# A graph network on one core: the message stage spread over five node tiles

## The diff under test

Each link of a tile's chain now sits in its own period: tile n is aggregated, n-1 normalised (inner), n-2 goes through the MLP, n-3 through the outer normalisation, n-4 through the top-k product, n-5 through the top-k search. ACT takes the ReLU of the message rows from PSUM. The variance is no longer copied with epsilon added; ACT's square root adds it as its bias. The outer scale and the residual are folded into two fused operations, and the outer bias is added to `X` in the GCN stage. The transposes back, the inner transposes, the edge transpose and the MLP products have PSUM banks of their own, and the MLP sums four buffers (`GT`).

```diff
-        GT = work[:, 6:8, :]
+        GT = [work[:, 5 + k, :] for k in range(4)]
-        mlp_ps = ps[:, 6, 0:D]
+        back_ps, tv, mlp_ps, edge_t = ps[:, 3, 0:D], ps[:, 5, 0:D], ps[:, 6, 0:D], ps[:, 7, 0:P]
-        tv = ps[:, 7, 0:D]
-        tb = [ps[:, 2 + b, D:2 * D] for b in range(2)]
+        def pipelined(e, depth, body):
+            q0 = NT * (PH_INTER - 1)
+            for n in range(depth):
+                body(n, (q0 + n) // 2, (q0 + n) % 2)
+            with e.Fori(0, (NT - depth) // 2) as j:
+                for c in range(2):
+                    k = q0 + depth + c
+                    body(j * 2 + (depth + c), j + k // 2, k % 2)
+            for n in range(depth + (NT - depth) // 2 * 2, NT + depth):
+                body(n, (q0 + n) // 2, (q0 + n) % 2)
+        def within(n, back):
+            return not isinstance(n, int) or 0 <= n - back < NT
...
 (ScalarE; each step under "if within(n, k)", k the tile's distance)
+            def message_rows(n, par):
+                wait(act, s_agg, n + (NT * 3 + 1 + CR))
+                wait(act, s_inner, n)
+                act.activation(irow, agg[par][:, 0:D], ACT.Relu, scale=msg_back).then_inc(s_aggfree, 1)
+            def outer_deviation(n, k):
+                wait(act, s_varO, n * 2 + (k + 1))
+                act.activation(sd_o, mv_o[:, 1:2], ACT.Sqrt, bias=(eps_inner, eps_outer)[k]).then_inc(s_stdO, 1)
+            def inter(n, h, par):
+                    message_rows(n - 1, 1 - par)
+                    edge_copy(n)
+                    inner_deviation(n - 1)
+                    outer_deviation(n - 3, 0)
+                    mlp(n - 2, 0)
+                    transpose_out(n - 4)
+                    mlp(n - 2, 1)
+                    outer_deviation(n - 3, 1)
+                    take_top(n - 4, par)
+                    mlp(n - 2, 2)
+                    inner_rows(n - 1)
+            pipelined(act, 5, inter)
...
 (VectorE: norm() and the GCN stage)
-                variance(eps)
-                chain(inverse_deviation(k))
+                spread()
+                dve.drain()
+                return scaled(rows_, into, k)
...
+                dve.tensor_tensor(node(X, n), node(X, n), late["b_out"], ALU.add)
...
 (VectorE: i = tile n-1 inner, o = tile n-3 outer, t = tile n-5 top-k)
+                if t:
+                    wait(dve, s_z0, top + (g0 + 1 + CR))
+                pick(kept)
+                if i:
+                    wait(dve, s_aggfree, mine + (NT * 3 + 1 + CR))
+                    dve.tensor_tensor(irow, irow, node(R_, mine), ALU.add)
                 dve.drain()
+                strike(kept)
+                if i:
+                    dve.bn_stats(bn, irow)
                 dve.drain()
+                pick(cand)
+                if i:
+                    dve.bn_aggr(mv, bn).then_inc(s_varI, 1)
+                if o:
+                    wait(dve, s_tb, out_ + 1)
+                    dve.tensor_tensor(orow, back_ps, node(R_, out_), ALU.add).then_inc(s_tbfree, 1)
                 dve.drain()
+                strike(cand)
+                if o:
+                    dve.bn_stats(bn_o, orow)
                 dve.drain()
+                pick(cand)
+                if o:
+                    dve.bn_aggr(mv_o, bn_o).then_inc(s_varO, 1)
+                if i:
+                    wait(dve, s_stdI, mine + 1)
+                    dve.reciprocal(rs, sd)
+                dve.drain()
+                strike(cand)
+                if i:
+                    wait(dve, s_tv, mine)
+                    dve.tensor_scalar(inner_row, irow, mv[:, 0:1], rs, ALU.subtract, ALU.mult).then_inc(s_inner, 1)
...
 (six more steps, to hrow[0] of tile n-3 and the search's result of tile n-5)
+            pipelined(dve, 5, inter)
...
 (TensorE; each step under "if within(n, k)")
-                cuts = [0, 2, 6, 9, 15, 21, NT, NT, NT]
+                blocks(0, 2)
+                    edges_in(n)
+                    back(n - 3)
+                blocks(2, 5)
+                    mlp_layer(n - 2, 0)
+                blocks(5, 8)
+                    edges_add(n, par)
+                    top_transpose(n - 4)
+                blocks(8, 11)
+                    mlp_layer(n - 2, 1)
+                blocks(11, 14)
+                    top_multiply(n - 4)
+                blocks(14, 16)
+                    mlp_layer(n - 2, 2)
+                blocks(16, 22)
+                    inner_transpose(n - 1)
+                blocks(22, NT)
+            pipelined(pe, 5, inter)
```

More of the change, by code:

```diff
@@ L131, in build @@
         hT = [work[:, 2 + b, :] for b in range(2)]
-        top_row = work[:, 4, :]
-        GT = work[:, 6:8, :]
-        YT = work[:, 8, :]
         urow = work[:, 9, :]
-        inner_row, keep, cand = (work[:, k, :] for k in (10, 11, 12))
+        YT, keep1, orow = (work[:, k, :] for k in (1, 3, 4))
+        GT = [work[:, 5 + k, :] for k in range(4)]
+        irow, inner_row, keep0, cand = (work[:, k, :] for k in (9, 10, 11, 12))
+        keep = [keep0, keep1]
         count_scratch = work[:, 8:10, :].rearrange("p a d -> p (a d)")[:, 0:ET]
@@ L140, in build @@
         mv_all = work[:, 1, 0:2 * NT].rearrange("p (n s) -> p n s", s=2)
-        ve_all, sd_all, rs_all = (work[:, k, 0:NT] for k in (2, 3, 4))
+        sd_all, rs_all = (work[:, k, 0:NT] for k in (3, 4))
         mean_own = work[:, 6:8, :].rearrange("p a d -> p (a d)")
@@ L231, in build @@
         s_tb = sem("mlp_rows_back")
+        s_tbfree = sem("mlp_rows_read")
+        s_varI = sem("inner_variance_ready")
+        s_stdI = sem("inner_deviation_ready")
+        s_varO = sem("outer_variance_ready")
+        s_stdO = sem("outer_deviation_ready")
         s_ean = sem("edge_sums_at_hand")
@@ L540, in _ @@
             pool.memset(ea_now[:, :], 0.0)
+            pool.memset(eps_outer, LN_EPS).then_inc(s_const, 1)
+            pool.memset(eps_inner, LN_EPS_INTER).then_inc(s_const, 1)
             pool.memset(ones_row[:, :], 1.0).then_inc(s_const, 1)
@@ L577, in mlp_sums @@
                     wait(pool, s_y, n * 3 + (l + 1))
-                    pool.tensor_tensor(GT[:, (l + 1) % 2, :], GT[:, l % 2, :], YT, ALU.add).then_inc(s_g, 1)
+                    pool.tensor_tensor(GT[l + 1], GT[l], YT, ALU.add).then_inc(s_g, 1)
             with pool.Fori(0, NT) as n:
@@ L613, in _, with deviation @@
             take(NT - 1, 0, PER - 1)
-            def deviation(k):
+            def deviation(k, eps=eps_outer):
                 wait(act, s_var, k + 1)
-                act.activation(sd, ve, ACT.Sqrt).then_inc(s_std, 1)
+                act.activation(sd, mv[:, 1:2], ACT.Sqrt, bias=eps).then_inc(s_std, 1)
             def copy_transpose(g, par):
@@ L645, in row_phase @@
                 z(NT - 1, g0 + NT - 1, (g0 + NT - 1) % 2)
+            act.wait_ge(s_const, 9)
             act.wait_ge(s_var, 1)
-            act.activation(sd_all, ve_all, ACT.Sqrt).then_inc(s_std, 1)
+            act.activation(sd_all, mv_all[:, :, 1], ACT.Sqrt, bias=eps_outer).then_inc(s_std, 1)
             with act.Fori(0, NT // SB) as j:
@@ L688, in _, with edge_copy, inner_deviation @@
             g0 = NT * PH_INTER
-            ln0 = 2 * NT + 1
+            def message_rows(n, par):
+                wait(act, s_agg, n + (NT * 3 + 1 + CR))
+                wait(act, s_inner, n)
+                act.activation(irow, agg[par][:, 0:D], ACT.Relu, scale=msg_back).then_inc(s_aggfree, 1)
+            def edge_copy(n):
+                wait(act, s_eat, n + 1)
+                act.activation(eaT[:, :], edge_t[0:DE, :], ACT.Copy, scale=msg_scale[0:DE, :]).then_inc(s_eac, 1)
+            def inner_deviation(n):
+                wait(act, s_varI, n + 1)
+                act.activation(sd, mv[:, 1:2], ACT.Sqrt, bias=eps_inner).then_inc(s_stdI, 1)
+            def outer_deviation(n, k):
+                wait(act, s_varO, n * 2 + (k + 1))
+                act.activation(sd_o, mv_o[:, 1:2], ACT.Sqrt, bias=(eps_inner, eps_outer)[k]).then_inc(s_stdO, 1)
             def inner_rows(n):
@@ L694, in inner_rows @@
                 for k in range(2):
-                    a = act.activation(GT[:, 0, k * P:(k + 1) * P], tv[:, k * P:(k + 1) * P], ACT.Identity,
+                    a = act.activation(GT[0][:, k * P:(k + 1) * P], tv[:, k * P:(k + 1) * P], ACT.Identity,
                                        bias=mlp_col[:, 4, k:k + 1], scale=mlp_col[:, 3, k:k + 1])
@@ L704, in mlp @@
                 a.then_inc(s_y, 1)
[L706 to L721, removed]
-                    edge_copy(n)
-                if back1:
-                    inner_rows(n - 1)
[L725 to L741, removed]
+            def transpose_out(n):
+                wait(act, s_tp, n + (g0 + 1 + CR))
+                wait(act, s_mm, n + (g0 + CR))
+                act.activation(hT[0], tp[0], ACT.Relu).then_inc(s_hT, 1)
@@ new lines, in take_top @@
+            def take_top(n, par):
+                wait(act, s_mm, n + (g0 + 1 + CR))
+                if not (isinstance(n, int) and n < 2):
```

(192 more changed lines are left out.)

43 lines of the change are left out of this document (10 added, 33 removed).

## The computation

```python
def layer2(nodes, edges, senders, receivers):          # nodes = relu(layernorm(x))
    messages = concatenate([nodes[senders], edges]) @ W_message
    agg = segment_sum(messages, receivers)
    h = layer_norm(relu(agg) + nodes, ln_aggr_scale, ln_aggr_bias)      # eps 1e-6
    for i in range(3):                                  # MLP with skips
        y = h @ mlp_W[i] + mlp_b[i]
        h = h + (relu(y) if i < 2 else y)
    return layer_norm(nodes + h, ln_out_scale, ln_out_bias)             # eps 1e-6

h = relu(layernorm(x)); x = x + sage(h)                 # eps 1e-5
h = relu(layernorm(x)); x = x + gcn(h)
h = relu(layernorm(x)); x = x + layer2(h)
h = relu(layernorm(x))                                  # layer 3:
x = x + h @ W_self + mean_neighbours(top32(h @ W_neigh))
```

## Where the time went without the edit

| | |
|---|---|
| time, median of 3 runs | 1964.8 us (1963.81 to 1965.75) |
| profiled execution | 1964.03 us, its span 1962.2 us |
| PE busy | 1721.2 us (88%), weight loads 1285.1 us |
| DVE busy | 1141.7 us (58%) |
| ACT busy | 736.6 us (38%) |
| POOL busy | 364.9 us (19%) |
| mean granted PE clock | 0.954 |

### Profiler output for the unedited kernel

One profiled execution on the slowest core, in us unless ns is written; L12 is line 12 of the kernel. 1 busy time (PEld: TensorE's weight loads), 2 busy tenths in 40 slices (PEclk: granted clock), 3 DMA queues, 4 the chain that ended last, 5 costly groups with the idle time before them and its releaser, 6 DMA issues.

```text
span 1962.2 us, 47621 instructions
## 1 busy us (share of the span) xinstructions
PE 1721.2 (88%) x11659; PEld 1285.1 (65%) x11660; DVE 1141.7 (58%) x3359; ACT 736.6 (38%) x2169; POOL 364.9 (19%) x980
## 2 busy tenths in 40 slices
PE   2998999998973999999997999999888888884996
PEld 1555555555542777768886888888665566652886
DVE  5888888888786222223335666666367677774111
ACT  0988898888871111111111222222122222221000
POOL 1555555555543000000000000000011111110000
PEclk8999999999996999999998999999899999996998
DMA  2544554554463666633344665655211111110444
GB/s 64 163 134 123 154 152 122 161 144 123 133 201 98 173 174 175 178 105 132 118 135 124 180 170 156 181 164 159 71 53 60 60 53 52 52 52 17 150 150 149
DMA packets 302398, 246.01 MB, mean 125 GB/s; under 512 B 144042, under 2 KB 286182, under 8 KB 302310
## 3 DMA queue, kind: packets, MB, share of 16 engines
q1 hardware_dynamic: 302310, 245.19, 41.8%
HBM read 138.17 MB, written 99.31 MB: 121 GB/s over the span
## 4 chain that ended last, share of the span: by engine, by line
issue 61%; PE 26%; DVE 5%; POOL 2%; ACT 2%; DVEq 1%; ACTq 1%; SPq 0%; POOLq 0%; DMA 0%
PE ps L1249 17%; PE ps L1299 7%; POOL work L578 2%; ACT front L599 1%; DVE front L837 1%; DVE front L835 1%; ACT work L593 1%; PE ps L1234 0%; DVE work L958 0%; PE ps L1280 0%; ACTq L329 0%; DVE arena L969 0%; ACTq L338 0%; DVE arena L766 0%; ACTq L599 0%
## 5 line engine op out<-in xcount | busy, mean ns | idle before, releaser
L1299 PE MATMUL ps<-arena 128*128 128x256 f16 (+1 forms) x5000 | 597.9, 273 | 48.4 <-POOL arena L568 38.9
L1299 PEld LDWEIGHTS ps<-arena 128*128 128x128 f16 x5000 | 487.5, 98 | 146.4 <-issue 78.3
L1249 PE MATMUL ps<-front 128*128 128x400 bf16 x2580 | 480.4, 340 | 23.6 <-ACT front L599 20.5
L599 ACT ACTIVATE front<-front 128x128 bf16<-128x128 bf16 x1290 | 407.4, 389 | 55.9 <-issue 32.9
L1249 PEld LDWEIGHTS ps<-front 128*128 128x128 bf16 x2580 | 240.3, 99 | 195.8 <-ACT front L599 30.4
L1293 PE MATMUL ps<-arena 128*128 128x256 f32 x1250 | 280.3, 381 | 0.0
L556 POOL TENSOR_SCALAR front<-front,w_col 128x128 bf16<-128x128 bf16 x645 | 243.9, 384 | 164.5 <-DVE front L835 159.1
L578 POOL TENSOR_TENSOR work<-work 128x256 f32<-128x256 f32 x75 | 55.5, 740 | 1106.1 <-ACT work L702 1106.1
L1293 PEld LDWEIGHTS ps<-arena 128*128 128x128 f32 x1250 | 237.0, 191 | 31.5
L837 DVE TENSOR_SCALAR front<-iota,off_g,front 128x400 bf16<-128x400 f16 x645 | 253.9, 394 | 0.0
L835 DVE TENSOR_SCALAR front<-iota,front 128x128 bf16<-128x128 f16 x645 | 162.5, 252 | 89.0 <-PE ps L1249 68.5
(11 more groups left out here) (179 smaller groups left out, 1460.9 us busy)
## 6 DMA issues: line engine op xcount, KB each, us to landing
arena<-turned_blocks SPq DMA_DIRECT2D x75, 800.0 KB, 4.3
wgt_blocks<-arena SPq DMA_DIRECT2D x25, 1600.0 KB, 8.5
arena<-wgt_blocks SPq DMA_DIRECT2D x25, 1600.0 KB, 8.2
cnt_blocks<-work SPq DMA_DIRECT2D x25, 800.0 KB, 4.2
turned_blocks<-arena SPq DMA_DIRECT2D x25, 800.0 KB, 3.5
e_raw<-edge_features_padded SPq DMA_DIRECT2D x25, 576.0 KB, 7.8
edge_features_padded<-in_edge_attr SPq DMA_DIRECT2D x24, 512.0 KB, 9.5
out<-arena SPq DMA_DIRECT2D x24, 128.0 KB
```

What stands on the lines that cost most here:

```text
L599: m = act.activation(part_of(u, O_SW + a * P, P), part_of(u, O_S, P), ACT.Copy, scale=one(col[:, c, :], t))
L1249: return pe.matmul(out_, left, right, start=False, stop=True, skip_group_check=True)
L1299: m = pe.matmul(agg[par][:, 0:wide], BLK16[par][:, b * P:(b + 1) * P], ZH[zin(i)][:, b * ZW + part * D:b * ZW + part * D + wide], start=(b ...
```

## Timing with the edit

The edit saved 2.3% of the run time.

The kernel with the change takes 1918.5 us (median of 4 runs, 1915.3 to 1924.5) against 1965.3 us before (median of 4): 0.9766 of the time, 95% interval 0.974 to 0.979, 46.8 us less. The profiled execution took 1919.3 us, its span is 1917.4 us; the profiled execution before had a span of 1962.2 us.

What follows compares the result with a forecast made beforehand. The prediction took a ring through DVE's late outer normalisation to set the message stage's 15.2 us period. With 13.1 us periods, 275 plus 41 us gives 316 against 371.4, 55 us less: 1910 us, range 1892 to 1932.

Steps and rivals of the forecast that it cites:

- The ring that would be left: Message stage after the change: message copy, five DVE steps, outer square root, POOL's sum, PE from layer 1; 13.0 us, taken as 13.1.
- PE's own work: Message stage: PE's work left per period is 12.7 us by the rows, in truth about 11.3 us, since modelled ends overlap.
- DVE's work, put at 9.6 us a tile: Message stage: DVE's work left per period after some operations leave it, about 9.6 us.
- The ring of before: Message stage before: DVE's late outer normalisation, PE's transpose and wide product, ACT's copies, then the square root; 15.2 us a tile.
- its other sign of the ring: Message stage before: DVE stood 3.40 us for the square root that ACT takes only behind its copy of the wide product.
- The sum: Message stage, 25 tiles: 275 us and 41 us make 316 us against 371.4, so 55 us less.
- The 21 full periods: Message stage with the pipeline filled: 21 periods at 13.1 us, 275 us.
- The first four: Start of the message stage, pipeline not yet filled: the first four periods take 41 us.
- The tail: Behind the message stage's last block, now five tiles deep: left unchanged.
- The add in the GCN stage: GCN stage: one DVE add per tile beside a busy PE, said to cost nothing.
- The way to slower: Message stage: ACT's and DVE's in-order queues chain into a 15.5 us ring, tail grows 10 us; about 1975 us; slower 0.03.

## Afterwards

### Why the prediction was right on the time, and which step of it failed

**The main cause.** The spread of a tile's chain over five tiles gives the gain: a tile's MLP layers, its outer normalisation, the transpose and the wide product no longer stand in one ring, and the period falls from 15.2 us to 13.2 us in most periods. With the change's five tiles of depth and DVE's old operations put back (three adds of epsilon, the outer scale, bias and residual as four operations) the kernel took 1918.5 us, as with the whole change (1918.5), against 1965 before. With only DVE's lighter operations, at three tiles of depth, it took 1947.9 us. The two do not add: what the lighter work gains alone, 17 us, the depth contains already. What the PSUM banks of their own, PE's new order of products and the ReLU that moved from DVE to ACT give apart from the depth was not tried, so the cause is shown for the restructured stage as a whole. In the trace, PE's waits for DVE's rows, for ACT's copies and before each MLP layer, 30.9 us between 1500 and 1700 us before, are one wait of 22.9 us after, and the 25 tiles take 319.0 us instead of 371.4.

**The ring that would be left: right.** The prediction said that a tile's period would become 13.0 to 13.1 us, by a ring from the message copy through five DVE steps, the outer square root that ACT takes ahead of the MLP copy, and POOL's sum, with PE standing 1.6 us before MLP layer 1. The undisturbed period is 13.2 us and the wait 1.5 us; from the start of the message copy to layer 1 it takes 6.0 us, as the terms add up to, and from layer 1 to the next message copy 7.2 us where 6.9 was said. Three runs show that it is this ring that sets the period: with the MLP copy ahead of the square root the period was 11.4 us and the time 1868.2 us; with 1.07 us more of DVE work ahead of that root PE waited 1.0 us longer; and with the same work behind it the time was 1917.9 us, as without.

**PE's own work, estimated at 11.3 us a tile: right.** With the wait gone the period is 11.4 us, PE busy in 60.00 of 60 us. The Trainium skill, on its page "Perfetto Trace Analysis" (Identifying the Most-Contended Engine), says that the busy share of matmuls is not a good measure of how close PE is to its limit, because pipelined instructions look smaller in the trace. The trace agrees that the share misleads, but here it misleads upwards: before, the rows showed 12.7 us busy a tile, more than the 11.4 us in which the whole work fits. DVE's work, put at 9.6 us a tile, was about 8.8 us by the rows, below the period either way.

**The ring of before: this step failed.** The prediction called the 15.2 us a ring through DVE's outer normalisation, with its end late. That was taken from the 1.07 us that PE's weight load stood for DVE's row, but DVE's work was not what was late there: with some 1.2 us less of DVE work in it (two adds of 0.15 us and two of 0.43), the kernel kept its short period (14.5 us for 14.56), the weight load still waited 1.07 us, and DVE itself stood 0.69 us. The square root stood in ACT's queue behind the copy of MLP layer 2, so the ring ran through PE's layers, ACT's copies, POOL's sums and that root. With the root ahead of that copy every second period fell to 13.87 us. The 15.2 us is a mean of three kinds of interval: 14.56 us, 15.5 us where DVE was late in fact (PE waits 1.81 us), and 17.0 to 17.2 us where the clock was low besides. So the late DVE, on which the prediction's ring rests, is there in 11 of 22 intervals and not in the others. The 3.40 us for which DVE stood for the inner square root, its other sign of the ring, belong to the low clock too: in that interval the wide product took 3.49 us, and where it took 1.98 us DVE stood 1.8 to 1.9 us, as in the period behind it:

```profile
1616.06 0.16 DVE L859 RECIPROCAL small<-small 128x1 f32<-128x1 f32 x1 [1.79 <-ACT small L618]
```

That the forecast survived this is luck in part: the depth cuts either ring.

**The sum: 55 us against 46.8.** The 21 full periods were put at 275 us and measured 284.0, since their mean is 13.5 us: in five of them the lower clock, for which the prediction had no term, adds 1.6 us. The first four, put at 41 us, took 35.0. These two misses, 9 us and 6 us, lie in opposite directions and all but cancel, which is luck as well. The tail was left unchanged, and it nearly is (44.4 for 44.0). Together this gives 52.0 us in the stage.

Of that, 4.8 us of the profiled execution are lost again before the first layer begins. Of these, 3.4 us arise while the blocks are built (PE's step behind them starts at 580.0 us before and at 583.5 us after), in code that the diff does not touch. This stretch moves from run to run: in the change and three kernels with the same code ahead of the message stage that step starts between 580.0 and 583.5 us. What sets it was not tried, and stays open. The other 1.3 us the change adds itself. Its first square root reads epsilon as a bias, behind a wait for that constant, and the table load of ACT that belongs to this root now comes behind DVE's variance, while DVE waits for the root; in the kernel before it was done 19 us ahead of the root. First before, then after:

```profile
575.25 1.28 ACT L649 ACT_TABLE_LOAD   x1
```

```profile
598.75 1.28 ACT L673 ACT_TABLE_LOAD   x1 [20.06 <-DVE work L1003]
```

All seven kernels with this root have the load in that place; whether the bias or the added wait moves it was not tried. The add in the GCN stage, which was said to cost nothing, is seen once, at the end, where PE waits 3.74 us for DVE's row instead of 3.54.

**The way to slower.** The prediction's rival was that the in-order queues chain up into a ring of 15.5 us while the tail grows by 10 us; it gave 1975 us for that, where its own terms (21 such periods, 41 us for the first four, 10 us of tail) give about 1970. It did not come, but was near: one more microsecond of DVE work ahead of the outer square root took the period to 17.05 us and the time to 1987.6 us, 1.0% above before (0.6 to 1.4%). Of the 3.9 us that the period grew, 2.8 go to the lower clock.

### What to carry to other kernels

In a software pipeline with in-order queues, ask for each wait not which engine handed over last but what stood ahead of that operation in its own queue: a square root of 0.3 us that ACT had to wait for, placed ahead of a copy that could have gone first, cost 1.8 us a tile here, and its swap was worth as much as the whole deepening (50 against 47 us). At this depth, 1.07 us of DVE work off the ring was free, and the same work on it cost its length and more; so find the ring first, and then look for work that can be moved behind the hand-over before removing any. Work out the period as the longer of PE's own work and each ring, and do not take a mean period over intervals of different kinds for one ring.

### What the runs showed of the hardware

**A wait of PE can cost more than its length.** The clock fell behind waits of 1.8 us in five of eleven periods before, behind waits of 1.5 us in five of twenty with the change, and behind every wait of 2.5 us. In the kernel before, PE's row for the transposes and the wide product behind it:

```profile
1596.10 0.44 PE L1271 MATMUL ps<-ident,work 128*128 128x128 f32 x2 [1.81 <-DVE work L1171]
...
1597.09 3.49 PE L1280 MATMUL ps<-front,work 128*128 128x512 f32 x4 [0.33 <-ACT work L623]
```

The product takes 1.98 us in other periods. With the change, whose waits are 1.5 us, four of 19 steady intervals are 1.6 us longer (a layer of 1.77 us instead of 1.16); with three DVE operations more and waits of 2.5 us every period was lengthened, by some 2.8 us beyond the longer wait (granted clock 0.79); with matmul waits of 0.8 us (the lighter DVE work at three tiles of depth) or none (the MLP copy ahead of the square root) no steady interval was, and the clock was 1.00. Over the 3.4 us of the product shown above the granted clock was 0.55 of full speed, and 0.52 over the 6.3 us behind one of the 2.5 us waits: nearly all of it at 1.2 GHz, where 1.00 is 2.4 GHz. The Trainium skill's page "TensorE: Matmul & The Clock Gate" (A second HAM failure mode: psum-queue depth-cycling) tells of a kernel whose clock oscillates because PE idles briefly between groups of matmuls. These traces agree for the waits from 1.5 us on, and show no such fall behind those of 0.8 us.

**DVE and POOL lengthen each other.** With the lighter DVE work and the square root ahead of the copy of MLP layer 2, a DVE operation of 0.41 us took 0.96 beside POOL's sum in every second period, and in the others POOL's sum took 0.85 us instead of 0.72. The Trainium skill's page "SBUF — State Buffer" (Who interferes with whom) says that the two share a pair of ports, which the one that issues first keeps for its whole instruction. The longer sum agrees, as DVE began 0.15 us ahead of it; the longer DVE operation does not, as it began 0.08 us ahead of POOL's by the records and was lengthened all the same. Spans on POOL are rough, so the order of the two may not be what the records say.

**Epsilon as the bias of the square root is not free:** 0.29 us instead of 0.20 for a root of 128x1, against 0.15 us of DVE saved and a drain.
